# Splitting the output product of a differential attention layer, moving its key and query copies, and widening the attended products of two rotary layers

**Profiler page.** The page is one execution under the profiler, slowest core; times in us unless marked ns, Lnnn a source line. Parts: engine busy times, 40 slices in busy tenths (PEclk is TensorE's granted clock), DMA queues, the critical chain, the costliest instruction groups (busy, mean ns, idle before and its releaser), DMA issues. The chain is left out here.

```text
span 2785.6 us, 56025 instructions
## 1 busy us (share of the span) xinstructions
PE 2327.6 (84%) x17626; PEld 2001.8 (72%) x17626; DVE 1847.3 (66%) x5088; ACT 1645.5 (59%) x5872; POOL 876.3 (31%) x1072
## 2 busy tenths in 40 slices
PE   2221499999979999999659994899999989999966
PEld 1010499999967888888439994688888879999844
DVE  3876466666667777777587774777777735555543
ACT  3221377777756666666417773788888845555521
POOL 0533333333322222222325553454455200000010
PEclk9555699999989999999859997999999999999988
DMA  5101300000000000000137774111111010000000
GB/s 217 38 21 56 111 5 4 6 4 6 4 1 1 0 0 0 0 0 0 70 119 260 251 246 133 18 18 18 17 17 17 2 39 6 6 6 6 2 0 30
DMA packets 64762, 122.04 MB, mean 44 GB/s; under 512 B 11085, under 2 KB 51312, under 8 KB 62520
## 3 DMA queue, kind: packets, MB, share of 16 engines
q0 software_dynamic: 23568, 63.85, 8.5%
q1 hardware_dynamic: 41128, 57.40, 5.9%
HBM read 99.65 MB, written 24.18 MB: 44 GB/s over the span
## 5 line engine op out<-in xcount | busy, mean ns | idle before, releaser
L1271 ACT ACTIVATE p<-bank,nm 128x128 f32<-128x128 f32 x896 | 317.6, 383 | 68.1 <-DVE nm L1437 68.1
L1589 POOL TENSOR_TENSOR work<-work 128x512 f32<-128x512 f32 x128 | 162.5, 1269 | 542.0 <-DVE work L1423 542.0
L476 PE MATMUL bank<-work,weights_a 128*128 128x128 f32 x2048 | 252.6, 277 | 1.2 <-ACT qko L610 0.7
L476 PEld LDWEIGHTS bank<-work,weights_a 128*128 128x128 f32 x2048 | 247.3, 194 | 7.6 <-ACT qko L610 0.9
L146 PE MATMUL bank<-weights_b_r,qko_r 128*128 128x256 f32 x1536 | 214.5, 289 | 0.0
L1437 DVE TENSOR_REDUCE nm<-bank 128x4 f32<-128x512 f32 x256 | 164.8, 685 | 62.5 <-PE bank L1118 62.5
L1271 ACT ACTIVATION_READ_ACCUMULATOR p<-bank,nm 128x1 f32 x896 | 198.9, 222 | 0.0
L146 PE MATMUL bank<-weights_b_r,xT_hi 128*128 128x256 f32 (+1 forms) x640 | 192.1, 337 | 0.9 <-ACT qko L1260 0.9
L146 PEld LDWEIGHTS bank<-weights_b_r,qko_r 128*128 128x128 f32 x1536 | 191.6, 190 | 0.5 <-DVE qko_r L740 0.4
L146 PE MATMUL bank<-weights_a_r,xT_hi 128*128 128x512 f32 (+1 forms) x384 | 154.6, 403 | 10.7 <-ACT qko L1260 4.6
L1118 PEld LDWEIGHTS bank<-qko 64*128 64x128 f32 x2048 | 124.3, 187 | 52.1 <-issue 50.8
(11 more groups left out here) (431 smaller groups left out, 6765.6 us busy)
## 6 DMA issues: line engine op xcount, KB each, us to landing
moe_out<-work SPq DMA_DIRECT2D x47, 256.0 KB, 2.9
weights_b<-l0a_wg_in SPq DMA_DIRECT2D x1, 2304.0 KB, 10.3
X<-x_in SPq DMA_DIRECT2D x1, 2048.0 KB, 17.5
weights_a<-l0x_wq_in SPq DMA_DIRECT2D x1, 2048.0 KB, 12.1
weights_a<-l0x_wo_in SPq DMA_DIRECT2D x2, 1024.0 KB, 19.0
work<-ctxT_in SPq DMA_DIRECT2D x32, 64.0 KB, 1.8
work<-ctx_in SPq DMA_DIRECT2D x32, 64.0 KB, 1.7
weights_b<-l0f_wq_in SPq DMA_DIRECT2D x1, 2048.0 KB, 8.7
```

What stands on the lines that cost most here:

```text
L476: mm = nc.tensor.matmul(PQ[:, b * P:(b + 1) * P], W["wq"].whole[:, t, c], B.xT32[:, t * P:(t + 1) * P], start=(t == 0), stop=(t == KT - 1))
L1271: e = nc.scalar.activation(p_buf(h, a)[:, b * P:(b + 1) * P], PSs[a][:, b * P:(b + 1) * P], ACT.Exp, bias=B.nm[:, j:j + 1], accum_out=B.su ...
L1589: nc.gpsimd.tensor_tensor(B.qr[:, :], B.t1[:, :], B.t2[:, :], ALU.add).then_inc(q_roped.sem, 1)
```

**Old kernel.**

| | before |
|---|---|
| time, median of 3 | 2787.5 us (2785.66 to 2788.72) |
| profiled execution, its span | 2787.38 us, 2785.6 us |
| TensorE busy | 2327.6 us, 84% of the span |
| VectorE busy | 1847.3 us, 66% |
| ScalarE busy | 1645.5 us, 59% |
| attended products of the rotary layer, first and last | 850.7 and 1354.8 us |
| output products of the differential layer, first and last | 1779.4 and 2239.7 us |
| attended products of two groups of the differential layer that follow each other, start | 2004.66 and 2012.15 us |

**Task.**

```python
# rotary layer: 32 query heads, 8 key/value heads, width 64
q, k = rope(x @ wq), rope(x @ wk); v = x @ wv
p = softmax(mask(q @ k.T / sqrt(64)))            # causal
x = x + concat_heads(p @ v) @ wo

# differential layer: 16 query heads, 4 key/value heads, width 128 = two halves of 64
q, k = rope(x @ Wq), rope(x @ Wk); v = x @ Wv
p1 = softmax(mask(q[..., :64] @ k[..., :64].T / sqrt(64)))   # window of 64
p2 = softmax(mask(q[..., 64:] @ k[..., 64:].T / sqrt(64)))
p = relu(p1 - lam * p2); p = p / (p.sum(-1) + 1e-6)
x = layernorm(x + concat_heads(p @ v) @ Wo)
```

**Patch.** In the differential layer the output weights are split into high and low parts during the first tile, the attended output is copied out as a high part by ScalarE and a low part by VectorE (a new operation in each step), and the output product becomes twelve float32r products (three for each of four heads) in place of four float32 products. Its probability buffers move to other storage. Its attended product becomes one matmul of 512 columns in place of four of 128. ScalarE copies turned keys and queries between the two halves of the exponentials instead of behind them. In the rotary layer the attended products become four of 256 columns in place of eight of 128. The helper, unchanged, and the diff; left out are lines that only follow the new shape of the probability buffers and the lists of semaphores:

```diff
--- before.py
+++ after.py
@@ -115,7 +115,7 @@
         return {
             "wq": Weights(two(b[:, 2048:6144]), two(ra(0, 4096)), two(rb(2048, 6144))),
             "wkv": Weights(grouped(b[:, 6144:8192]), grouped(ra(4096, 6144)), grouped(rb(6144, 8192))),
-            "wo": Weights(heads(b[:, 8192:12288])),
+            "wo": Weights(heads(b[:, 8192:12288]), heads(ra(6144, 10240)), heads(rb(8192, 12288))),
         }
     return {
         "wqT": Weights(c),
@@ -1047,15 +1047,14 @@
     n_loads = 16 * sum(w.raw is not None for w in W.values()) + 48
     both = lambda f, w: (f(w.hi), f(w.lo))
     parts = lambda f, pair: (f(pair[0]), f(pair[1]))
-    late = B.p_late.rearrange("p (b n) -> p b n", b=2)
+    by_head = lambda t: t.rearrange("p (b k) -> p b k", b=4)
+    late = [B.v[:, :, 3 * P:4 * P], by_head(B.ctx4[:, :])]

     def p_buf(h, a):

-        if not diff:
-            return B.p[:, h % 2, a, :]
-        if a == 1:
-            return B.p[:, h % 2, 1, :]
-        return B.p[:, h, 0, :] if h < 2 else late[:, h - 2, :]
+        if not diff or a == 1 or h < 2:
+            return by_head(B.p[:, h % 2, a, :])
+        return late[h - 2]

     def groups(eng, body):

@@ -1073,8 +1072,7 @@

     def split_high(g):
         nc.scalar.activation(W["wq"].hi[:, :, g * GW:(g + 1) * GW], W["wq"].raw[:, :, g * GW:(g + 1) * GW], ACT.Copy, scale=L.scale)
-        if not diff:
-            nc.scalar.activation(W["wo"].hi[:, 4 * g:4 * g + 4, :], W["wo"].raw[:, 4 * g:4 * g + 4, :], ACT.Copy)
+        nc.scalar.activation(W["wo"].hi[:, 4 * g:4 * g + 4, :], W["wo"].raw[:, 4 * g:4 * g + 4, :], ACT.Copy)
         nc.scalar.activation(W["wkv"].hi[:, g, :, :], W["wkv"].raw[:, g, :, :], ACT.Copy).then_inc(w_high.sem, 1)

     def split_low(dve, g):
...
@@ -1126,15 +1123,13 @@
                     pe.wait_ge(*pT_ready((s - j + 1) * halves))
                     if on(j + 1):
                         pe.wait_ge(*oT_ready(s - j))
-                    for b in range(4):
-                        if diff:
-                            mm = nc.tensor.matmul(PO[:, b * P:(b + 1) * P], B.v[:, v, 0:P],
-                                                  B.pT[:, 0, b * P:(b + 1) * P], start=True, stop=True)
-                        else:
-                            for a in range(2):
-                                mm = nc.tensor.matmul(PO[64 * a:64 * a + 64, b * P:(b + 1) * P],
-                                                      B.v[:, v, (b // 2) * 64:(b // 2) * 64 + 64],
-                                                      B.pT[:, a, b * P:(b + 1) * P], start=True, stop=True)
+                    if diff:
+                        mm = nc.tensor.matmul(PO[:, :], B.v[:, v, 0:P], B.pT[:, 0, :], start=True, stop=True)
+                    for k in range(0 if diff else 2):
+                        c = slice(2 * k * P, 2 * (k + 1) * P)
+                        for a in range(2):
+                            mm = nc.tensor.matmul(PO[64 * a:64 * a + 64, c], B.v[:, v, 64 * k:64 * k + 64], B.pT[:, a, c],
+                                                  start=True, stop=True)
                     mm.then_inc(attended.sem, 1)

                 def turn_p(j, a):
...
@@ -1168,14 +1163,9 @@
                     pe.wait_ge(*oT_ready(s - lag + 1))
                     if h == 0:
                         pe.wait_ge(*y_read(i))
-                    if diff:
-                        for b in range(4):
-                            mm = nc.tensor.matmul(PY[:, 0:D], B.oT32[:, h % 2, b * P:(b + 1) * P], W["wo"].raw[:, h * 4 + b, :],
-                                                  start=(h == 0 and b == 0), stop=(h == N - 1 and b == 3), skip_group_check=True)
-                    else:
-                        mm = product(nc, PY[:, 0:D], [(parts(lambda t: t[:, h % 2, b * P:(b + 1) * P], B.oT),
-                                                       both(lambda t: t[:, h * 4 + b, :], W["wo"])) for b in range(4)],
-                                     first=(h == 0), last=(h == N - 1), skip_group_check=True)
+                    mm = product(nc, PY[:, 0:D], [(parts(lambda t: t[:, h % 2, b * P:(b + 1) * P], B.oT),
+                                                   both(lambda t: t[:, h * 4 + b, :], W["wo"])) for b in range(4)],
+                                 first=(h == 0), last=(h == N - 1), skip_group_check=True)
                     if h == N - 1:
                         mm.then_inc(y_done.sem, 1)

@@ -1245,10 +1235,7 @@

             def copy_oT(s, g, j):
                 act.wait_ge(*attended(s - j + 1))
-                if diff:
-                    nc.scalar.activation(B.oT32[:, (g - j) % 2, :], PO[:, :], ACT.Copy).then_inc(oT_ready.sem, 1)
-                else:
-                    nc.scalar.activation(B.oT[0][:, (g - j) % 2, :], PO[:, :], ACT.Copy).then_inc(oT_high.sem, 1)
+                nc.scalar.activation(B.oT[0][:, (g - j) % 2, :], PO[:, :], ACT.Copy).then_inc(oT_high.sem, 1)

             def copy_pT(s, j):
                 act.wait_ge(*p_turned((s - j) * halves + 1))
@@ -1268,18 +1255,19 @@
                         act.wait_ge(*(relued(s - 3) if diff else p_turned(2 * (s - 4) + 2)))
                     for b in range(4):
                         j = a * 4 + b
-                        e = nc.scalar.activation(p_buf(h, a)[:, b * P:(b + 1) * P], PSs[a][:, b * P:(b + 1) * P],
+                        e = nc.scalar.activation(p_buf(h, a)[:, b, :], PSs[a][:, b * P:(b + 1) * P],
                                                  ACT.Exp, bias=B.nm[:, j:j + 1], accum_out=B.sums[:, h, j:j + 1])
                     e.then_inc(exped.sem, 1)
                     if a == 0 and not diff and on(4):
                         copy_oT(s, g, 4)
+                    if a == 0 and diff and on(1):
+                        copy_qk(s, g)

             def relu(s, g):
                 h = (g - 3) % N
                 act.wait_ge(*u_ready(s - 2))
                 for b in range(4):
-                    c = slice(b * P, (b + 1) * P)
-                    r = nc.scalar.activation(p_buf(h, 0)[:, c], p_buf(h, 1)[:, c], ACT.Relu, accum_out=B.dsum[:, b:b + 1])
+                    r = nc.scalar.activation(p_buf(h, 0)[:, b, :], p_buf(h, 1)[:, b, :], ACT.Relu, accum_out=B.dsum[:, b:b + 1])
                 r.then_inc(relued.sem, 1)

             def square(i):
@@ -1310,7 +1298,7 @@
                     copy_v(s, g)
                 if on(2):
                     exponentials(s, g, on)
-                if on(1):
+                if on(1) and not (diff and on(2)):
                     copy_qk(s, g)
                 if diff:
                     if on(4):
@@ -1431,6 +1419,12 @@
                 nc.vector.tensor_tensor(o4[:, :, 1, :], q4[:, :, 0, :], table(sin[:, hd // 2:hd], P // hd),
                                         ALU.mult).then_inc(k_read.sem, 1)

+            def low_oT(s, g, j):
+                dve.wait_ge(*oT_high(s - j + 1))
+                c = (g - j) % 2
+                nc.vector.tensor_tensor(B.oT[1][:, c, :], PO[:, :], B.oT[0][:, c, :].bitcast(F32),
+                                        ALU.subtract).then_inc(oT_ready.sem, 1)
+
             def maxima(s):
                 for a in range(2):
                     dve.wait_ge(*scored(2 * (s - 2) + 1 + a))
...
@@ -1486,6 +1479,8 @@
                 if diff:
                     if on(4):
                         renormalise(s, g)
+                    if on(5):
+                        low_oT(s, g, 5)
                     if on(7) and g == 2:
                         variance(i)
                     if on(8) and g == 3:
@@ -1504,9 +1499,7 @@
                     if on(3):
                         divide(s, g)
                     if on(4):
-                        dve.wait_ge(*oT_high(s - 3))
-                        nc.vector.tensor_tensor(B.oT[1][:, g % 2, :], PO[:, :], B.oT[0][:, g % 2, :].bitcast(F32),
-                                                ALU.subtract).then_inc(oT_ready.sem, 1)
+                        low_oT(s, g, 4)
                     if on(5) and g == 0:
                         residual(i)
                     if on(0) and g == 1:
...
@@ -2980,7 +2973,8 @@
         B.xs = sb("xs", [P, D])
         two = lambda name, w: (sb(f"{name}_hi", [P, w], F32R)[:, :], sb(f"{name}_lo", [P, w], F32R)[:, :])
         B.xT = two("xT", D)
-        B.cT, B.c = two("cT", P), two("c", P)
+        B.ctx4 = sb("ctx4", [P, 4 * P])
+        B.cT, B.c = (tuple(chip.over("ctx4", (2 * j + k) * P, P) for k in range(2)) for j in range(2))
         B.qko = sb("qko", [P, 8 * GW])
         B.v = sb("v", [P, 4, GW])
         B.p = sb("p", [P, 2, 2, GW])
@@ -3067,8 +3061,6 @@
         B.qT = B.qko[:, 0:2 * GW].rearrange("p (b n) -> p b n", b=2)
         B.kT = B.qko[:, 2 * GW:4 * GW].rearrange("p (b n) -> p b n", b=2)
         B.qT2 = tuple(chip.over("qko", k * 2 * GW, 2 * GW).rearrange("p (b n) -> p b n", b=2) for k in range(2))
-        B.p_late = B.qko[:, 6 * GW:8 * GW]
```

(19 more changed lines are left out.)

**Effect.** New time over old: 0.995, so faster.

| | before | after |
|---|---|---|
| time, median of 5 | 2787.16 us | 2773.34 us (2772.03 to 2774.4) |
| profiled execution, its span | 2787.38 us, 2785.6 us | 2773.45 us, 2771.7 us |
| TensorE busy in all | 2327.6 us | 2311.4 us |
| VectorE busy in all | 1847.3 us | 1888.0 us |
| mean granted TensorE clock | 0.917 | 0.913 |

The ratio is 0.995, with a 95% interval of 0.9936 to 0.9965: faster by 0.5%.

What follows compares the result with a forecast made beforehand. The prediction took TensorE's work to bound the differential layer. Its terms, 22 - 5 - 5 + 3 = 15 us of gain, led to a forecast of 2772 us, with a range of 2760 to 2789 us.

Steps and rivals of the forecast that it cites:

- TensorE as the limit: Differential layer: TensorE is busy for the whole 100 us window, VectorE and ScalarE wait for it; a group takes 7.49 us.
- 0.34 us a group from TensorE: Differential layer: 0.22 us from the split output product, 0.12 us from the wide attended product; 22 us over 64 groups.
- 5 us back in the steady groups: Differential layer: fuller VectorE slows some tiles, and copies delay the exponentials' second half by about 1 us; 5 us lost.
- 5 us for splitting the weights: Differential layer's first tile: four times some 1.4 us of VectorE for splitting the output weights, mostly exposed; 5 us lost.
- 3 us from the rotary layer: Rotary layer: wider attended products give perhaps 0.05 us a group, 3 us gained.

**Why the prediction was right, and where its terms were not.**

The prediction was 2772 us, in sum 22 us of gain in TensorE's work, 5 us back for a fuller VectorE and later exponentials, 5 us for splitting the weights, and 3 us of gain in the rotary layer. Measured were 2773.34 us, from 2787.16 us. Half of the mechanism was right: TensorE's work in the differential layer got shorter, by the 0.33 us a group that were forecast as 0.34 us. That this alone would shorten a group was wrong, two of the other terms did not come, and one was missing. That the sum came within 2 us is luck: the misses cancelled.

**The main cause: the split output product cut TensorE's work by 0.30 us a group, and the earlier key copy is what let the kernel use it.** With the split undone alone the kernel took 2782.60 us and 7.41 us a group. With the copies put back alone it took 2791.35 us and 7.45 us a group, slower than the kernel before (2787.27 us): of the gain in TensorE's work 2.0 us were left over the 59 groups of the steady stretch, the rest went into a wait, and the splitting of the weights was still paid. With the copies moved alone, on the kernel before, it took 2784.39 us and 7.44 us a group. So neither part is worth more than 3 us by itself, and together they brought 7.49 us a group down to 7.11 us, 22.6 us in these 59 groups.

- *TensorE as the limit.* Half right. The prediction took TensorE's own work for what sets the group, since TensorE was busy throughout and the other engines waited for it. But a loop through ScalarE was as long as that work, within 0.05 us (7.49 us a group, and 7.44 us with the loop opened by the moved copies alone): attended product, copy of its output, eight exponentials, key copy, the next key projection, scores, attended product. In the kernel before, the key projection's first load starts 0.11 us after the end of the key copy (2009.25 + 0.34):

```profile
2009.25 0.34 ACT L1260 ACTIVATE qko<-bank 128x128 f32<-128x128 f32 x1
...
2009.70 0.19 PEld L146 LDWEIGHTS bank<-weights_a_r,xT_hi 128*128 128x128 f32 x1 [0.20 <-issue]
...
2009.92 0.28 PE L146 MATMUL bank<-weights_b_r,xT_hi 128*128 128x256 f32 x1
...
2010.04 0.28 PE L146 MATMUL bank<-weights_a_r,xT_lo 128*128 128x256 f32 x1
```

  TensorE was fully busy in the window and yet a shorter product alone would have brought hardly anything. The prediction took the moved copies for a cost (a second half of the exponentials later by 1 us, waited for by the next mask product); they were the condition of the gain, and in the steady groups no mask product waited. Moving the keys alone gave 7.10 us a group, so the keys, not the queries, close the loop; the later queries then cost 0.32 us once a tile.
- *0.34 us a group from TensorE.* The sum held (2.72 to 2.39 us from the attended product to the turned keys), its two terms missed by 0.08 us in opposite directions. The prediction priced the split at 0.22 us, by the lengths of two merged records, 1.89 and 1.67 us; it gave 0.30 us. The better rows are starts within a product: a float32 matmul of 256 columns every 0.43 us (four in 1.73 us), a float32r one every 0.12 us (2009.92 and 2010.04 us above), and four of the first less twelve of the second are 0.29 us. The wide attended product gave 0.04 us where 0.12 us were forecast, from an estimate of 0.87 us up to the next product's start: with the split undone alone that distance is 0.96 us, and the narrow form of the kernel before had 0.99 us. The columns are the same in both forms.
- *5 us back in the steady groups* for a fuller VectorE and later exponentials. Wrong: VectorE rose to 91% in the steady stretch, and TensorE waited for none of it.
- *5 us for splitting the weights.* About right: with the split undone alone the first tile, up to its fourth group's mask product, took 36.16 us, with it 42.57 us, so 6.4 us, at 1.4 us a group on VectorE as estimated and with some of it at half clock. The moved copies saved 2.2 us there (36.16 us in place of 38.34 us with them alone on the kernel before), so the first tile got 4.2 us longer in all.
- *3 us from the rotary layer.* Wrong: 515.8 us became 515.7 us. Its attended product has the same columns as before, 1.09 and 1.08 us.
- *Not foreseen: 5.4 us between the last full group and the next layer's first tile,* where TensorE's clock fell to half. Sixteen matmuls of 2.05 us took 3.78 us, twice, at a granted clock of 0.57 in place of 1.00. With TensorE's idle time there filled by matmuls that count for nothing the clock stayed at 1.00 at the next layer's head, the whole stretch took 6.0 us less, and the kernel took 2764.81 us. That the clock is the cause is shown by this for 4.1 us of it: from the next layer's first turned tokens on, 14.14 us before, 18.29 us in the changed kernel and 14.15 us with the idle time filled. Why it fell there stays open. TensorE had been idle for the same 2.19 us in the kernel before, where it did not fall; with the copies put back alone, or only the keys moved, this part took 14.14 us as well, with the attended product narrow again 15.48 us, and with the split undone 18.24 us. So the fall does not belong to one part of the change, and each of these figures is one execution: in 25 runs of the kernel before the mean granted clock lay between 0.914 and 0.917 and the time between 2785.23 and 2791.42 us. The narrow attended product, in other respects the changed kernel, lost 2.4 us less in the whole stretch and took 2770.98 us, so this stretch can hide what a small term is worth.

**What to carry to other kernels.**

An engine that is busy in every slice can still sit in a loop with another engine of just its own length; look whether a load or a matmul regularly begins 0.1 us after the end of another engine's line, and shorten the loop together with the work. Price a product by the distance between the starts of its own matmuls, and count columns, not instructions. Neither the length of a merged record nor the distance to the next product's start will do: in the changed kernel the cheaper split product starts 1.83 us ahead of the turned keys (2003.31 to 2005.14 us), and the dearer float32 product of the kernel before only 1.73 us ahead of them. The record of the split product's first matmul starts 0.52 us ahead of the second's, the others 0.12 us apart. When a stage gets shorter, look at the clock of the stage behind it before a few microseconds are put down to an edit: the same work there took between 14.1 and 18.3 us in the kernels of this case.

**What the runs showed of the hardware.**

- A float32 product of 256 columns takes 0.43 us of TensorE (four in 1.73 us, 2013.14 to 2014.87 us in the kernel before), a float32r one 0.12 us (starts at 2010.94 and 2011.06 us in the changed kernel), so three of the second kind still cost less than one of the first, 0.36 us. The Trainium skill, page "FP8 and Floating Point Precision", section "TensorE Precision Notes", gives true FP32 four passes through the array. The ratio of 3.6 here is near that, if a float32r product is taken for one pass, which no run here shows.
- Fewer and wider matmuls with the same columns saved 0.04 us in one layer (records of 1.16 and 1.12 us) and 0.01 us in the other (1.09 and 1.08 us).
- Granted clock behind the steady stretch: 1.00 and near 0.5 (2.4 and 1.2 GHz). In the changed kernel it fell in the drain, as 1.99 us of idle TensorE ended (2208 us), in the 5.40 us of idle time ahead of the weight combination (2225 us), and again at the head of the next layer, as 2.19 us of idle time ended (2245.7 us); in the kernel before only in the 5.40 us ahead of the weight combination (2243 us). Filled idle time kept it up in the first and the third. The Trainium skill, page "TensorE: Matmul & The Clock Gate", section "What's actually happening", says that the throttled state is the default and activity releases it; the run with filled idle time agrees, with a granted clock of 1.00 in place of 0.57 at that head.
